# Cross-attention and FP4 feed-forward on eight cores: key stacks split in place and moved inside SBUF, plain fp32 products, new engine orders

**Profile.** How to read it: one execution, slowest core, us unless ns; L and a number is a source line. 1 busy time by engine, 2 the same in 40 slices (tenths; PEclk the granted TensorE clock), 3 DMA queues, 4 the chain that set the end, 5 groups by cost and what they waited for, 6 DMA issues and landing times.

```text
span 139.2 us, 2980 instructions; the slowest of 8 cores (133.2 to 139.2 us)
## 1 busy us (share of the span) xinstructions
PE 110.5 (79%) x1127; PEld 82.7 (59%) x1127; DVE 95.8 (69%) x205; ACT 64.2 (46%) x139; POOL 65.5 (47%) x93
## 2 busy tenths in 40 slices
PE   0002658993492999999999999999999989799981
PEld 0001212451261776878677777778888878798881
DVE  2415999830199740779958998538569989999921
ACT  3026603260025230767438883695673456644310
POOL 3040994910002991000879312003976879999500
PEclk9999999999867579999999999999999999999999
DMA  2999799979927994044903000000000000000111
GB/s 61 254 301 324 222 175 230 193 137 173 197 68 126 190 228 184 11 169 121 185 7 126 0 0 5 1 5 2 5 0 0 0 5 0 5 0 21 32 40 34
DMA packets 11999, 13.35 MB, mean 96 GB/s; under 512 B 4104, under 2 KB 10448, under 8 KB 11984
## 3 DMA queue, kind: packets, MB, share of 16 engines
q1 hardware_dynamic: 11984, 13.14, 40.0%
HBM read 10.40 MB, written 2.71 MB: 94 GB/s over the span
## 4 chain that ended last, share of the span: by engine, by line
PE 47%; DMA 21%; DVE 17%; POOL 5%; SPq 4%; issue 2%; ACT 1%; POOLq 0%; DVEq 0%
PE psum L1114 9%; DMA key_t<-in_keys_t 8%; PE psum L1179 6%; PE psum L1106 6%; DMA query_rows<-q_lo 6%; PE psum L1210 5%; PE psum L1018 5%; PE psum L1177 5%; DMA key_stack<-key_rows 4%; PE psum L1083 4%; PE psum L1054 3%; DMA key_rows<-k_hi 3%; DVE w_g L778 3%; DVE w_raw L774 2%; DVE neg_max L740 2%
## 5 line engine op out<-in xcount | busy, mean ns | idle before, releaser
L740 DVE TENSOR_REDUCE neg_max<-psum 100x1 f32<-100x361 f32 x64 | 30.9, 522 | 16.0 <-PE psum L1179 15.5
L543 ACT ACTIVATE probs<-psum 128x400 f32<-128x400 f32 (+1 forms) x48 | 22.6, 504 | 21.6 <-PE psum L1210 21.5
L417 POOL TENSOR_TENSOR w_part_hi<-w_g,w_top 128x1536 fp32r<-128x1536 f32 (+1 forms) x3 | 8.2, 2739 | 30.1 <-DVE w_g L778 30.1
L1018 PE MATMUL psum<-ones 128*128 128x361 f16 x74 | 18.1, 359 | 1.4 <-ACT wd_lo L560 0.8
L1177 PE MATMUL psum<-ones 128*100 128x361 f16 x32 | 12.7, 398 | 6.9 <-DMA key_stack<-key_rows 4.2
L1179 PE MATMUL psum<-key_stack,query_stack 96*100 96x361 f16 x48 | 17.2, 370 | 0.0
L1210 PE MATMUL psum<-query_stack,key_stack 97*128 97x200 f16 (+1 forms) x96 | 15.0, 258 | 0.0
L1018 PEld LDWEIGHTS psum<-ones 128*128 128x128 f16 x74 | 8.2, 112 | 7.9 <-issue 4.5
L1210 PEld LDWEIGHTS psum<-query_stack,key_stack 97*128 97x128 f16 (+1 forms) x96 | 9.0, 113 | 3.8 <-issue 1.4
L1114 PE MATMUL psum<-wgu_hi,x_hi 128*100 128x352 f32 x32 | 10.8, 339 | 0.0
L1184 PE MATMUL psum<-k_hi,q_hi 32*100 32x361 f16 x16 | 7.3, 530 | 4.3 <-DVE neg_max L740 2.6
(11 more groups left out here) (109 smaller groups left out, 258.9 us busy)
## 6 DMA issues: line engine op xcount, KB each, us to landing
key_stack<-key_rows SPq DMA_DIRECT2D x12, 180.5 KB, 6.1
val_ones<-in_values SPq DMA_DIRECT2D x4, 408.0 KB, 5.1
key_t<-in_keys_t SPq DMA_DIRECT2D x4, 361.0 KB, 10.0
query_stack<-query_rows SPq DMA_DIRECT2D x12, 100.0 KB, 4.8
w_raw<-in_w_gate SPq DMA_DIRECT2D x1, 768.0 KB, 9.6
w_raw<-in_w_up SPq DMA_DIRECT2D x1, 768.0 KB, 12.2
key_rows<-k_hi SPq DMA_DIRECT2D x4, 180.5 KB, 6.5
key_rows<-k_lo SPq DMA_DIRECT2D x4, 180.5 KB, 6.2
```

The costliest lines, as they stand in the source:

```text
L417: nc.gpsimd.tensor_tensor(by_block(w_part[k][:, 0:w_n[i]]), by_block(w_g[i][:, :]), per_block((w_top, w_low)[k][i][:, :], P, w_n[i]), ALU. ...
L543: nc.scalar.activation(probs[kt][0:rows, j, :, :].rearrange("p g q -> p (g q)"), psum[0:rows, SCORE + n % 2, 0:GS * S], ACT.Exp).then_inc( ...
L740: nc.vector.tensor_reduce(neg_max[b % 2][:, h:h + 1], psum[0:S, MAXB + (H * b + h) % MAX_BANKS, 0:L], AX.X, ALU.max, negate=True).then_inc ...
L1018: nc.tensor.matmul(psum[:, TURN, 0:cols], ones[:, 0:P], ones[:, 0:cols], start=True, stop=True)
```

**Timings so far.**

| | us |
|---|---|
| median of 3 runs | 140.48 (139.21 to 142.06) |
| the profiled execution's own time | 141.35 |
| its span, slowest of 8 cores (133.2 to 139.2) | 139.2 |
| TensorE busy, weight loads | 110.5 (79%), 82.7 (59%) |
| VectorE busy | 95.8 (69%) |
| ScalarE busy, GpSimd busy | 64.2 (46%), 65.5 (47%) |
| VectorE's 64 reductions to the row maximum | 30.9, mean 522 ns; 16.0 idle before them |
| the three GpSimd products per weight | 2.7 each |
| fp16 filler matmuls of 361 columns, 20 in a row | 3.07 |

**Computes.**

```python
# x [32,100,256], ctx [32,361,256], mask [32,1,100,361] (all zeros here), 16 heads of 16
def attention(q, k, v, mask, wo_w, wo_b):        # fp32
    scores = einsum('bhqd,bhkd->bhqk', heads(q), heads(k)) + mask      # no 1/sqrt(d): scores are large
    ctx = einsum('bhqk,bhkd->bhqd', softmax(scores), heads(v))
    return relu(ctx @ wo_w.T + wo_b)
def fp4(x):                                      # in blocks of 16 along the last dimension
    scale = max(max|block| / 6, 1e-12)
    return GRID[searchsorted(MID, |x / scale|)] * sign(x) * scale      # GRID 0 .5 1 1.5 2 3 4 6
def ffn(x, w_gate, w_up, w_down):                # 256 -> 704 -> 256, every operand through fp4
    h = silu(fp4(x) @ fp4(w_gate).T) * (fp4(x) @ fp4(w_up).T)
    return fp4(h) @ fp4(w_down).T
x = x + attention(layernorm(x), ctx, ctx, mask, ...)
x = x + ffn(layernorm(x), ...)
```

**Patch.**

- Batch 0's keys come from the host already three times above each other as an fp32 stack (`key_3`, 96 partitions); ScalarE writes them as fp16 into the stack, and the low group is subtracted in place.
- Batches 1 to 3 are split as before, but 12 small transfers per batch copy the parts from SBUF to SBUF. The queries' parts are stacked along the free dimension and come into place by an fp16 transpose; nothing goes through HBM.
- `x` and the mask are laid out by partition on the host; `x` is loaded in two pieces (batch 0 first), each tensor in shares of 96 and 4 partitions.
- The feed-forward multiplies plain fp32 operands, one product in place of three; the weights have one part, 12 groups of transposes in place of 24. Silu becomes `0.5 * gate * (1 + tanh(gate / 2))`, with one more VectorE pass.
- Two PSUM banks in place of three hold maxima; a spare bank takes filler matmuls; six tiles hold exponentials in place of three. Every engine's order is new.

```diff
-            def spill(src, dst, done):
-                sp.dma_start(dst, src).then_inc(done, 16)
-            def stack(src, dst, r, done):
-                sp.dma_start(dst[PAIR * r:PAIR * (r + 1)].rearrange("p (k j) n -> p k j n", k=HALVES),
-                             src.rearrange("(j p) k n -> p k j n", j=JS)).then_inc(done, 16)
+            def load_key_stacks(k):
+                pairs = slice(k * JS, (k + 1) * JS)
+                sp.dma_start(key_3[0:ROWS3, pairs, :], keys_3[:, pairs, :]).then_inc(key_3_loaded[k], 16)
             def stack_keys(b, part):
                 slot_free(b)
-                sp.wait_ge(k_spilled[b][part], 16)
-                for r in ((0, 2), (1,))[part]:
-                    stack(key_rows[b][part], key_stack[:, b % STACKS], r, k_stacked[b])
+                sp.wait_ge(s[("k_high", "k_low")[part]], b)
+                src = (k_hi, k_lo)[part][b % 2]
+                for r in STACK_ROWS[part]:
+                    for j in range(JS):
+                        dst = key_stack[PAIR * r:PAIR * (r + 1), b % STACKS].rearrange("p (k j) n -> p k j n", k=HALVES)[:, :, j, :]
+                        sp.dma_start(dst, src[PAIR * j:PAIR * (j + 1), :, :]).then_inc(k_stacked[b][part], 16)
...
-            load_x()
+            load_x(0)
             load_mask()
+            load_key_stacks(0)
+            load_x(1)
+            load_key_stacks(1)
+            load_keys(1)
+            load_values(3)
             load_weight(0)
+            load_keys(2)
+            load_projection()
             stack_ones()
+            stack_keys(1, 0)
+            stack_keys(1, 1)
+            stack_keys(2, 0)
+            stack_max(0)
...
+            def high_key_stacks(k):
+                act.wait_ge(key_3_loaded[k], 16)
+                pairs = slice(k * JS, (k + 1) * JS)
+                nc.scalar.copy(key_stack[0:ROWS3, 0, pairs, :], key_3[0:ROWS3, pairs, :]).then_inc(s["k_high_3"], 1)
+            def low_key_stacks(k):                     # one half on VectorE, one on GpSimd
+                low = key_stack[0:PAIR, 0, pairs, :]
+                nc.vector.tensor_tensor(low, key_3[0:PAIR, pairs, :], low, ALU.subtract).then_inc(k_low_3[k], 1)
+            def take_tanh(u):
+                nc.scalar.activation(tanh[u % slots["h"]][:, :], gate[u], ACT.Tanh, scale=0.5).then_inc(s["tanh_ready"], 1)
-            def low_h(u):
-                nc.vector.tensor_tensor(lo, h_turn[u % 2], hi.bitcast(F32), ALU.subtract).then_inc(s["h_low"], 1)
+            def gated(u):
+                nc.vector.scalar_tensor_tensor(silu[i][:, :], tanh[i][:, :], 1.0, gate[u], ALU.add, ALU.mult).then_inc(s["h_gated"], 1)
...
             def turn_weights(i, n, after=None):
-                fill_turn_bank(1)
-                    last = nc.tensor.transpose(turn_bank(rows, BANK).bitcast(F32R)[:, col:col + cols], src, ident_r[0:cols, 0:cols])
+                    last = nc.tensor.transpose(turn_bank(rows, BANK)[:, col:col + cols], src, ident[0:cols, 0:cols])
-            def split_product(dst, lhs, rhs, steps, first=True, last=True):
-                terms = [(l, r, k) for k in steps for l, r in ((0, 0), (0, 1), (1, 0))]
+            def half_product(dst, u, c0):
+                for k in range(HALVES):
+                    last = nc.tensor.matmul(dst[u], x_t[b % slots["x"]][:, k, :], wgu[:, k, cols], start=(k == 0), stop=(k == HALVES - 1))
...
                 def max_scores(b, h):
-                    if b in (1, 2):
-                        nc.tensor.matmul(dst, ones[:, 0:S], ones[:, 0:L], start=True, stop=True)
-                    if b:
-                        last = nc.tensor.matmul(dst, query_stack[0:SPLIT_ROWS, b % STACKS, a, c, :], key_stack[0:SPLIT_ROWS, b % STACKS, a, :], ...)
-                    else:
-                        last = nc.tensor.matmul(dst, q_hi[0][rows, half, c, :], k_hi[0][rows, half, :], ...)
+                    last = nc.tensor.matmul(dst, query_stack[0:SPLIT_ROWS, b % STACKS, a, c, :], key_stack[0:SPLIT_ROWS, b % STACKS, a, :], ...)
```

More of the change, by code:

```diff
@@ L33 @@
 KT = len(KEYS)
+SHARES = [slice(0, 96), slice(96, S)]
 UNITS = JS * KT
 VW = DH + 1
+PAIRS = H // 2
+SPLIT_ROWS = 3 * PAIR
+STACKS = 3
+ROWS3 = 3 * PAIR
+F16_MAX = 65504.0
 INTER = 704
@@ L162, in xattn_ffn @@
         proj_bank = psum[0:S, TURN, 0:D]
[L163 to L171, removed]
+        h_turn = [psum[:, bank, 0:PT * S] for bank in H_BANKS]
@@ L177, in xattn_ffn @@
+            h_valued h_amaxed h_scaled h_raised h_inverted h_ratioed h_magic h_rounded h_gridded h_dequantized h_turned h_copied
+            gate_ready up_ready tanh_ready h_gated part_summed y_ready stored""".split()
         s = {n: sem(n) for n in names}
-        x_loaded, mask_loaded, wo_loaded = sem("x_loaded"), sem("mask_loaded"), sem("wo_loaded")
+        x_loaded = [sem(f"x_loaded{i}") for i in range(2)]
+        mask_loaded, wo_loaded = sem("mask_loaded"), sem("wo_loaded")
+        key_3_loaded, k_low_3 = ([sem(f"{k}{half}") for half in range(HALVES)] for k in ("key_3_loaded", "k_low_3"))
@@ L179, in xattn_ffn @@
         key_loaded = [sem(f"key_loaded{b}") for b in range(B)]
[L180 to L184, removed]
+        k_stacked = [[sem(f"k_stacked{b}_{part}") for part in range(2)] for b in range(B)]
@@ L197, in w_turns @@
             tiles, n = W_TILES[i]
[L198 to L205, removed]
-                else:
[L207 to L210, removed]
+            v = w_raw[i][:, :].rearrange("p (t k) -> p t k", t=tiles)
+            if i < 2:
+                for k in range(HALVES):
+                    for t0, t1 in ((0, BANK // P), (BANK // P, NT)):
+                        srcs = [(v[0:min(P, INTER - t * P), t, k * P:(k + 1) * P], min(P, INTER - t * P)) for t in range(t0, t1)]
+                        lo = i * INTER + t0 * P
+                        yield srcs, P, wgu[:, k, lo:lo + sum(c for _, c in srcs)]
+            else:
+                for k0, k1 in ((0, 2), (2, 3), (3, 5), (5, 6)):
+                    rows = DOWN_TILES[k0][1]
+                    srcs = [(v[:, t, n:n + rows], P) for n, _ in DOWN_TILES[k0:k1] for t in range(tiles)]
+                    yield srcs, rows, wd[0:rows, k0:k1, :].rearrange("p k n -> p (k n)")
         TURNS = [list(w_turns(i)) for i in range(PIECES)]
@@ L346, in _ @@
             store(3)
+            for b in range(B):
+                sp.wait_ge(max_row[b], 16)
             sp.wait_ge(s["stored"], 16 * B)
@@ L615, in _ @@
[L615 to L631 removed]
+            high_queries(2)
@@ new lines, in _ @@
+            normalize_queries(3)
+            mask_queries(1, 0)
+            turned_max(0)
+            mask_queries(1, 1)
+            high_queries(3)
+            mask_queries(2, 0)
+            w_abs(0)
+            mask_queries(2, 1)
+            for n in range(0, 12):
+                exponentials(0, n)
+            mask_queries(3, 0)
+            w_copy(0, 0)
+            copy_att(0)
+            mask_queries(3, 1)
+            w_copy(0, 1)
+            high_keys(3)
+            turned_max(1)
@@ L632, in _ @@
+            w_copy(0, 2)
+            w_copy(0, 3)
+            w_abs(1)
+            for n in range(0, 6):
                 exponentials(1, n)
-            w_copy(0, 7)
-            for n in range(4, 10):
+            normalize_x(0)
+            for n in range(6, 10):
                 exponentials(1, n)
-            w_copy(1, 0)
+            turned_max(2)
             for n in range(10, 12):
                 exponentials(1, n)
-            turned_max(2)
-            normalize_x(0)
-            exponentials(2, 0)
+            copy_att(1)
@@ L642, in _ @@
+            w_copy(1, 0)
+            for n in range(0, 2):
+                exponentials(2, n)
             w_copy(1, 1)
-            exponentials(2, 1)
-            copy_att(1)
             for n in range(2, 4):
@@ L660, in _ @@
-            w_copy(1, 5)
-            exponentials(2, 11)
-            w_copy(1, 6)
+            copy_x(0)
+            for n in range(10, 12):
+                exponentials(2, n)
+            turned_max(3)
+            normalize_x(1)
+            take_tanh(0)
             copy_att(2)
-            w_copy(1, 7)
-            for n in range(0, 2):
+            for n in range(0, 4):
                 exponentials(3, n)
-            normalize_x(1)
-            for n in range(2, 6):
+            take_tanh(1)
@@ L881, in _ @@
                 read_max(1, h)
+            w_maxima(1)
+            read_max(1, 15)
             read_max(2, 0)
+            w_invert(1)
+            for h in range(1, 3):
+                read_max(2, h)
+            reciprocal_sums(0)
+            read_max(2, 3)
             turned_max16(1)
-            for h in range(1, 6):
+            for h in range(4, 10):
                 read_max(2, h)
-            low_queries(3)
-            for h in range(6, 9):
+            normalize_att(0)
+            for h in range(10, 12):
@@ L902, in _ @@
+            for h in range(0, 4):
                 read_max(3, h)
-            maxima("x", 0)
```

(280 more changed lines are left out.)

910 lines of the change are left out of this document (346 added, 564 removed).

**Outcome.** New time over old: 0.9616, so faster.

| | before | after |
|---|---|---|
| median, us | 140.73 (139.21 to 142.06, 4 runs) | 135.17 (134.19 to 136.25, 4 runs) |
| ratio to before | 1 | 0.9616 (95% interval 0.9496 to 0.9736) |
| spans of the 8 cores in the profiled execution | 133.2 to 139.2 | 125.1 to 133.4 |

What follows compares the result with a forecast made beforehand. Transfers bound the opening, VectorE's maxima follow, then a feed-forward with TensorE and VectorE nearly full. 140.5 - 10 (opening) - 5 (maxima stretch) - 1 (feed-forward +4 and -5, tail about -1), rounded to 124 us; 114 to 136 in 8 of 10.

Steps and rivals of the forecast that it cites:

- The opening: Up to batch 1's first maximum: transfer-bound; copies inside SBUF let batch 1's stack stand at 26 to 28 us, saving about 10.
- The stretch from batch 1's first maximum to the last maxima turned: After the opening: fewer filler products, weight transposes and GpSimd passes shrink 50 us to about 45, 5 us more saved.
- The feed-forward: Last 52 us, TensorE and VectorE nearly full: fp32 costs about 4 us, an earlier start gives back about 5.
- the price of plain fp32: Feed-forward, TensorE: 352 columns take about 0.59 us against 0.49; 32 products plus the last layer's smaller ones, about 4 us.
- the earlier start that Tanh allows: Feed-forward's start: Tanh shares Exp's table, so first products start among the last exponentials, giving back about 5 us.
- The way to a slower kernel: Opening and feed-forward: 36 small transfers queue behind bulk loads, batch 1 starts no earlier than 37 us; 145 us, slower 0.10.
- Two PSUM banks for maxima in place of three: Part of the feared slower case: two banks in place of three plus slower fp32 products add 4 us.

**Why the direction was right and the size wrong.**

The main cause of the 5.6 us that the kernel gained is the earlier start of batch 1, whose key and query parts no longer go through HBM on their way into the stacks. Its first maximum comes at 26.3 us in place of 37.6 on the slowest core, which is 11.3 us, twice the whole gain; over the cores the median moved by 9.8 us, from 35.6 to 25.8. With the round trip of the keys alone put back, in a form in which the queue waits for every write, the median was 31.8 us and the kernel took 144.8 us against 135.17. So the keys' copies hold some 6.0 of the 9.8 us. What holds the other 3.8 was not tested: the write of the queries, which took 7.82 us in the opening's chain of waits before, batch 0's ready stack and the new order of loads all changed at once.

Half of the 11.3 us was lost again, in the two stretches behind the opening: 11.3 gained - 1.9 from there to the last maxima turned - 3.5 in the feed-forward is 5.9, and the spans differ by 5.8 (139.2 and 133.4). Against the forecast these stretches were 6.6 and 4.7 us too long (51.6 against 45, 52.7 against 48), which is all of the distance from 124 to 135.17 us.

1. **The opening was forecast well.** The forecast had batch 1's stack at 26 to 28 us, a gain of about 10, from 12 copies at 0.59 us each, and batch 0's maxima ending at about 26. The trace has 0.59 us for an issue; TensorE starts on batch 1's stack at 26.0 us without having waited for a transfer; batch 0's maxima end at 25.3, and the first maximum of batch 1 comes at 26.3.

2. **The stretch from batch 1's first maximum to the last maxima turned failed, by one load.** The forecast took 5 us off it (50 to 45); on the slowest core it grew to 51.6. The step that failed was to price the copies by what they do for batch 1 alone. They also hold the queue for everything issued behind them: the load of the second weight was issued behind 24 copies at 33.6 us and landed at 40.9, VectorE stood still for 3.1 us in its fixed order, TensorE idled 2.7 us behind it, and its mean granted clock was then 0.61 over 13 us. Cores where the weight came in time took 44.3 us. The metric counts the slowest core: the median span fell by 8.7 us (136.35 to 127.65), the slowest by 5.8. With that load exchanged for one needed later, the stretch was 44.2 to 46.3 us on all cores and the kernel took 130.71 us.

   That the stretch then met the forecast 45 may be luck in part. The forecast's reason was less work, and the filler products in this stretch did fall from 65 to 24. But in the kernel before the clock had fallen here too, on all eight cores and on the slowest to a mean of 0.63 from 37 to 50 us, after waits of TensorE (on that core 4.24 us for batch 1's stack, then 2.51 for VectorE); on the changed kernel's cores 5 and 7 it stayed at 1.00 from 20 to 70 us. Those 13 us hold up to 4.8 us of lost clock (13 x 0.37, an estimate), as much as the forecast 5, and no run separates the two.

3. **The feed-forward failed by the price of plain fp32 and by the clock.** The forecast was +4 us for plain fp32 and -5 us for the earlier start that Tanh allows; measured is +3.5. The price was mis-sized: 352 columns were put at 0.59 us against 0.49 and the last layer at next to nothing; the trace has 0.62, and 0.48 for three fp32r products, and for 256 columns 0.46 and 0.36, which over 32 and 24 products is 6.9 us. With three fp32r products in place of each fp32 product, the low parts left out, the stretch fell from 51.0 us, where the clock held, to 44.1; 1.5 us of this is a wait of TensorE that went away in that run, so the price by the stretches is 5.4 us. By either count it is not 4. The -5 us came out in size: 44.1 is 5.0 below the 49.1 of the kernel before, and ScalarE loads a table once (1.28 us) where it loaded two. Whether the earlier start gave it or the steps that the change leaves out (low parts, half the weight transposes) was not tested. What was missing altogether is that wait of 1.5 us in the first gate products and the lower clock behind it, 1.6 us on the slowest core: -5.0 + 5.4 + 1.5 + 1.6 is the 3.5 measured. With the second gate product in another PSUM bank the wait moved to the next product and shrank to 0.5 us, the clock stayed at its full level, and the stretch was 50.0 us on all eight cores.

   Of a plain fp32 product the Trainium skill says ("FP8 and Floating Point Precision", TensorE Precision Notes) that it makes four passes through the array; the trace agrees, with 0.62 us for one fp32 product of 352 columns and 0.161 for one fp32r product, 3.9 times as much.

4. **The stall of the small VectorE operation was not forecast.** It starts behind a GpSimd pass of 2.59 us and ends with it, 2.16 us for 16 columns, and TensorE's wait of 1.5 us comes from it: in the run with three fp32r products, where it took 0.11 us, there was no wait. The Trainium skill says ("SBUF — State Buffer", Who interferes with whom) that VectorE's `tensor_scalar` can enter a two-port mode, and that VectorE in such a mode and GpSimd exclude each other for a whole instruction through a shared pair of ports; the trace agrees, as the two end within 0.03 us of each other. The other way round it happens earlier, on all eight cores: a GpSimd operation on 100x1 elements takes 2.04 us beside a VectorE pass of 1.75 (0.19 elsewhere), the two end within 0.05 us on core 1, and TensorE then waits 1.70 us. No run takes this wait out.

5. **The way to a slower kernel was half seen.** The prediction feared that the bulk loads hold up the small copies. It came the other way round: the small copies held up a bulk load. Two PSUM banks for maxima in place of three, which it feared too, were not tested by themselves; with two the stretch still reached 44 us.

**What to carry to other kernels.**

Splitting one transfer into many small ones on one queue has two prices: its own chain, and the delay of everything issued behind it; follow the next load that an engine with a fixed order needs. Behind a wait of TensorE a lower clock can cost as much again: here a wait of 1.5 us was followed by one that cost 1.6 us on five of eight cores. A core that just misses a load pays where another does not, so look at all cores and not at one chain. Price products by their steady rate in the trace, and all of them: here three fp32r products took a fifth less time than one fp32 product, the work of making low parts not counted. And before a shorter stretch is credited to less work, compare its granted clock before and after.

**What was not expected of the hardware.**

- After 2.7 us without work TensorE's mean granted clock was 0.61 over the next 13 us, though it was then busy for 12.84 of them; a product of 361 columns took 0.30 us in place of 0.16.
- After the same wait of 1.49 us the clock fell on one core (2.35 us for two products) and not on another (1.40 us).
- A VectorE operation on 100x16 elements took 2.16 us beside a GpSimd pass, and 0.17 us elsewhere; a GpSimd operation on 100x1 took 2.04 us beside a VectorE pass, and 0.19 us elsewhere.
